# Another split of the PSUM banks in a mixture-of-experts feed-forward: 2 gate, 3 up, 3 down banks, no loop over experts

## The reference, cut to the part that the change touches

1024 rows of width 128 go through 8 experts (hidden width 512) and a shared expert (hidden width 128). Every expert is computed for every row, and the routing weights enter as factors.

## Time and profile before

| what | value |
|---|---|
| time, median of 3 | 1914.89 us (1904.91 to 1918.21) |
| time of the profiled execution | 1904.49 us |
| its span | 1902.6 us |
| TensorE (PE) busy | 1797.7 us, 94% |
| VectorE (DVE) busy | 1532.3 us, 81% |
| ScalarE (ACT) busy | 1107.9 us, 58% |
| GpSimd (POOL) busy | 257.1 us, 14% |

### The profile page before, as it was taken

One profiled execution on the slowest core, in us unless ns is written; L12 is line 12 of the kernel. 1 busy time (PEld: TensorE's weight loads), 2 busy tenths in 40 slices (PEclk: granted clock), 3 DMA queues, 4 the chain that ended last, 5 costly groups with the idle time before them and its releaser, 6 DMA issues.

```text
span 1902.6 us, 31827 instructions
## 1 busy us (share of the span) xinstructions
PE 1797.7 (94%) x9267; PEld 898.4 (47%) x9267; DVE 1532.3 (81%) x2480; ACT 1107.9 (58%) x1354; POOL 257.1 (14%) x321
## 2 busy tenths in 40 slices
PE   3888799999999999999999999999999999998888
PEld 3774344444444444444444444444444444444545
DVE  6876788888888888888878788878787878747776
ACT  3234266666666666666666666665656666675554
POOL 3911497000000000000000000000000000002444
PEclk7988899999999999999999999999999999999999
DMA  4001020000000000000000000000000000000000
GB/s 126 1 11 34 17 67 21 1 0 0 0 0 0 0 0 0 0 0 0 0 0 0 0 0 0 0 0 0 0 0 0 0 0 1 1 1 1 1 7 6
DMA packets 15359, 14.01 MB, mean 7 GB/s; under 512 B 5839, under 2 KB 13779, under 8 KB 14934
## 3 DMA queue, kind: packets, MB, share of 16 engines
q1 hardware_dynamic: 15318, 13.48, 2.4%
HBM read 12.96 MB, written 0.52 MB: 7 GB/s over the span
## 4 chain that ended last, share of the span: by engine, by line
issue 80%; POOL 9%; PE 5%; DVE 4%; ACT 1%; DMA 0%; POOLq 0%; DVEq 0%
PE PS L1323 5%; POOL z_arena L527 3%; POOL w_arena L522 2%; POOL w_arena L518 2%; POOL w_arena L520 2%; DVE w_arena L881 0%; DVE w_arena L874 0%; DVE w_arena L895 0%; DVE st L797 0%; DVE w_arena L865 0%; DMA w_arena<-in_x 0%; DVE w_arena L892 0%; DVE m_arena L889 0%; DVE rs L776 0%; DVE mv L827 0%
## 5 line engine op out<-in xcount | busy, mean ns | idle before, releaser
L655 ACT ACTIVATE p_arena<-PS 128x1024 f16<-128x1024 f32 (+1 forms) x480 | 484.8, 1010 | 546.3 <-PE PS L1323 546.0
L1323 PE MATMUL PS<-a_arena,z_arena 128*128 (+1 forms) x2832 | 746.4, 380 | 3.8 <-DVE a_arena L1009 3.6
L1323 PE MATMUL PS<-p_arena,z_arena 128*128 128x512 f16 x2832 | 747.3, 379 | 1.4 <-ACT p_arena L665 0.3
L1016 DVE TENSOR_TENSOR p_arena<-p_arena 128x1024 f16<-128x1024 f32 (+1 forms) x480 | 581.4, 1211 | 130.3 <-ACT p_arena L658 120.3
L990 DVE TENSOR_REDUCE mxs<-PS 128x512 f32 (+1 forms) x900 | 583.4, 668 | 101.5 <-PE PS L1323 99.0
L658 ACT ACTIVATE p_arena<-PS 128x1024 f32<-128x1024 f32 (+1 forms) x480 | 481.6, 1003 | 0.0
L1323 PEld LDWEIGHTS PS<-a_arena,z_arena 128*128 (+1 forms) x2832 | 275.0, 98 | 332.0 <-DVE a_arena L1009 4.1
L1323 PEld LDWEIGHTS PS<-p_arena,z_arena 128*128 (+1 forms) x2832 | 272.4, 98 | 316.0 <-ACT p_arena L665 8.8
L1323 PE MATMUL PS<-z_arena,a_arena 128*128 (+3 forms) x1024 | 353.0, 362 | 15.2 <-DVE mxs L990 7.8
L527 POOL TENSOR_TENSOR z_arena<-z_arena 128x512 f16<-128x512 f32 x66 | 76.4, 1159 | 1491.6 <-ACT z_arena L717 1491.6
L1323 PEld LDWEIGHTS PS<-z_arena,a_arena 128*128 (+1 forms) x1024 | 98.9, 98 | 154.6 <-DVE mxs L990 25.0
(11 more groups left out here) (245 smaller groups left out, 993.0 us busy)
## 6 DMA issues: line engine op xcount, KB each, us to landing
w_arena<-in_L_ffn_gate_up_w SPq DMA_DIRECT2D x8, 512.0 KB, 3.6
p_arena<-in_ctx SPq DMA_DIRECT2D x2, 1600.0 KB, 8.7
w_arena<-in_L_ffn_down_w SPq DMA_DIRECT2D x8, 256.0 KB, 4.0
a_arena<-in_L_xattn_Wkv SPq DMA_DIRECT2D x1, 1024.0 KB, 5.5
w_arena<-in_x SPq DMA_DIRECT2D x1, 512.0 KB, 4.4
a_arena<-in_L_xattn_Wo SPq DMA_DIRECT2D x1, 512.0 KB, 6.4
p_arena<-in_L_xattn_Wq SPq DMA_DIRECT2D x1, 512.0 KB
out<-m_arena SPq DMA_DIRECT2D x4, 64.0 KB, 1.6
```

What stands on the lines that cost most here:

```text
L655: s.activation(Phi[:, r % 3, 0:w], ps, ACT.Exp, scale=1 / SSC).then_inc(hi_ready, 1)
L1016: v.tensor_tensor(Plo[:, r % 3, 0:w], P32[:, r % 2, 0:w], Phi[:, r % 3, 0:w], ALU.subtract).then_inc(lo_ready, 1)
L1323: return t.matmul(o, l, r, start=start, stop=stop)
```

```diff
+UPS = DOWNS = 3
+DOWN0 = 2 + UPS
...
-            for e in range(4):
+            for e in range(E):
                 expert_act(1, e, e % 2)
-            with act.Fori(2, E // 2) as pair:
-                for par in range(2):
-                    expert_act(1, 2 * pair + par, par)
...
-                v.tensor_scalar(gcl[:, k % RING], PS[:, k % 2], lim, -lim, ALU.min, ALU.max).then_inc(f_clip, 1)
+                v.tensor_scalar(gcl[:, k % RING], PS[:, u % 2], lim, -lim, ALU.min, ALU.max).then_inc(f_clip, 1)
...
-                v.scalar_tensor_tensor(out=hid[:, k % RING], in0=PS[:, 2 + k % RING], scalar=HS / (XS * WS),
+                v.scalar_tensor_tensor(out=hid[:, k % RING], in0=PS[:, 2 + u % UPS], scalar=HS / (XS * WS),
...
-                v.scalar_tensor_tensor(out=acc[:, c, :], in0=PS[:, 6 + bank, 0:P], scalar=share,
+                v.scalar_tensor_tensor(out=acc[:, c, :], in0=PS[:, DOWN0 + n % DOWNS, 0:P], scalar=share,
...
-                if o == 0 and not (isinstance(u, int) and u < 2):
+                if o == 0 and u >= 2:
                     pe.wait_ge(f_clip, u - 1)
-                if o == 1 and not (isinstance(u, int) and u < RING):
-                    pe.wait_ge(f_hid, u + (1 - RING))
+                if o == 1 and u >= UPS:
+                    pe.wait_ge(f_hid, u + 1 - UPS)
                 xh, xl = xfhi[half], xflo[half]
-                bank, c = PS[:, 2 + k % RING if o else k % 2], slice(at, at + P)
+                bank, c = PS[:, 2 + u % UPS if o else u % 2], slice(at, at + P)
...
-                if not (isinstance(n, int) and n < 2):
-                    pe.wait_ge(dn_acc, n - 1)
-                o = PS[:, 6 + odd, 0:P]
+                if n >= DOWNS:
+                    pe.wait_ge(dn_acc, n + 1 - DOWNS)
+                o = PS[:, DOWN0 + n % DOWNS, 0:P]
...
-                    pe.wait_ge(dn_acc, TURNED - 1)
-                    half_turned(1, 6 + TURNED % 2).then_inc(dn_ps, 1)
+                    pe.wait_ge(dn_acc, TURNED + 1 - DOWNS)
+                    half_turned(1, DOWN0 + TURNED % DOWNS).then_inc(dn_ps, 1)
...
-            for e in range(4):
+            for e in range(E):
                 expert_pe(1, e, e % 2)
-            with pe.Fori(2, E // 2) as pair:
-                for par in range(2):
-                    expert_pe(1, 2 * pair + par, par)
```

More of the change, by code:

```diff
@@ L1206, in hidden, with down_acc @@
                     dve.wait_ge(f_lo, u + (1 - RING))
-                v.scalar_tensor_tensor(out=hid[:, k % RING], in0=PS[:, 2 + k % RING], scalar=HS / (XS * WS),
+                v.scalar_tensor_tensor(out=hid[:, k % RING], in0=PS[:, 2 + u % UPS], scalar=HS / (XS * WS),
                                        in1=sil[:, k % RING], op0=ALU.mult, op1=ALU.mult).then_inc(f_hid, 1)
-            def down_acc(n, bank, c, share):
+            def down_acc(n, c, share):
                 dve.wait_ge(dn_ps, n + 1)
-                if not (isinstance(n, int) and n < 2):
+                if n >= 2:
                     dve.wait_ge(dn_acc, n - 1)
-                v.scalar_tensor_tensor(out=acc[:, c, :], in0=PS[:, 6 + bank, 0:P], scalar=share,
+                v.scalar_tensor_tensor(out=acc[:, c, :], in0=PS[:, DOWN0 + n % DOWNS, 0:P], scalar=share,
                                        in1=acc[:, c, :], op0=ALU.mult, op1=ALU.add).then_inc(dn_acc, 1)
             def expert_acc(half, e, t):
-                share = cb[:, half, t, e:e + 1] if isinstance(e, int) else cb[:, half, t, bass.ds(e, 1)]
-                odd = (tile_of(half, e, t) if isinstance(e, int) else t) % 2
-                down_acc(tile_of(half, e, t), odd, HT * half + t, share)
+                down_acc(tile_of(half, e, t), HT * half + t, cb[:, half, t, e:e + 1])
             def tile_dve(half, e, kind, k, t):
@@ L1230, in tile_dve @@
                 elif kind == "shared":
-                    down_acc(shared_tile(half, t), t % 2, HT * half + t, 1 / (HS * WS))
+                    down_acc(shared_tile(half, t), HT * half + t, 1 / (HS * WS))
                 elif kind == "turned":
                     dve.wait_ge(dn_ps, TURNED + 1)
-                    turned(1, 6 + TURNED % 2).then_inc(xfT_v, 1)
+                    turned(1, DOWN0 + TURNED % DOWNS).then_inc(xfT_v, 1)
                     dve.wait_ge(xfT_v, 2)
@@ L1239, in tile_dve @@
                     dve.wait_ge(dn_ps, ROUTED + 1)
-                    v.tensor_copy(lg[:, 1], PS[:, 6 + ROUTED % 2, 0:HT * E].rearrange("p (c e) -> p c e", c=HT)).then_inc(rt_read, 1)
+                    v.tensor_copy(lg[:, 1], PS[:, DOWN0 + ROUTED % DOWNS, 0:HT * E].rearrange("p (c e) -> p c e", c=HT)).then_inc(rt_read, 1)
                     dve.wait_ge(rt_read, 2)
@@ L1294, in _ @@
             shared_dve(1)
-            for e in range(4):
+            for e in range(E):
                 expert_dve(1, e, e % 2)
-            with dve.Fori(2, E // 2) as pair:
-                for par in range(2):
-                    expert_dve(1, 2 * pair + par, par)
             hidden(unit_of(1, E - 1, 3), 1 + 1 + 3)
@@ L1717, in gate_up, with down @@
                 mm(bank, lo[:, c], xh, start=False).then_inc((f_gate, f_up)[o], 1)
-            def down(n, odd, ready, hid_hi, hid_lo, his, los):
+            def down(n, ready, hid_hi, hid_lo, his, los):
                 pe.wait_ge(f_lo, ready)
-                if not (isinstance(n, int) and n < 2):
-                    pe.wait_ge(dn_acc, n - 1)
-                o = PS[:, 6 + odd, 0:P]
+                if n >= DOWNS:
+                    pe.wait_ge(dn_acc, n + 1 - DOWNS)
+                o = PS[:, DOWN0 + n % DOWNS, 0:P]
                 for i in range(len(his)):
@@ L1733, in expert_down @@
                 at = slice(t * P, (t + 1) * P)
-                n = tile_of(half, e, t)
-                down(n, (n if isinstance(e, int) else t) % 2, unit_of(half, e, 3) + 1,
+                down(tile_of(half, e, t), unit_of(half, e, 3) + 1,
                      [hhi[:, par, i, at] for i in range(4)], [hlo[:, par, i, at] for i in range(4)],
@@ L1746, in tile_pe @@
                     at = slice(t * P, (t + 1) * P)
-                    down(shared_tile(half, t), t % 2, UNITS * half + 1, [shi[:, at]], [slo[:, at]], [SDhi], [SDlo])
+                    down(shared_tile(half, t), UNITS * half + 1, [shi[:, at]], [slo[:, at]], [SDhi], [SDlo])
                 elif kind == "turned":
-                    pe.wait_ge(dn_acc, TURNED - 1)
-                    half_turned(1, 6 + TURNED % 2).then_inc(dn_ps, 1)
-                else:
-                    pe.wait_ge(dn_acc, ROUTED - 1)
-                    half_routed(1, 6 + ROUTED % 2).then_inc(dn_ps, 1)
+                    pe.wait_ge(dn_acc, TURNED + 1 - DOWNS)
+                    half_turned(1, DOWN0 + TURNED % DOWNS).then_inc(dn_ps, 1)
+                else:
+                    pe.wait_ge(dn_acc, ROUTED + 1 - DOWNS)
+                    half_routed(1, DOWN0 + ROUTED % DOWNS).then_inc(dn_ps, 1)
             def shared_pe(half):
```

## The result

The changed kernel took 1892.32 us (median) against 1912.49 us for the kernel before in the same comparison: ratio 0.9893, 95% interval 0.9867 to 0.992, so 1.1% faster. Of the nine executions of the changed kernel one took 2707.33 us, at a granted TensorE clock of 0.65 where the other eight had 0.97 to 0.98, and the ratio leaves it out. The profiled execution took 1882.81 us, its span is 1881.0 us.

The account below looks back on a forecast made before the run. The prediction took TensorE's 19.9 us of idle time in the feed-forward as the most to be won, 15.0 us of it waiting for VectorE's accumulation. 1914.9 - 8 + 1 gave about 1907 us, range 1894 to 1917.

Parts of the forecast that it names:

- 8 us saved: Feed-forward: some 10 us from the third down bank's shorter waits, less what comes back where VectorE sets the pace.
- a chance of 0.08: Whole program: the chance given to the changed kernel being faster by over 1%; within 1% had 0.89.
- Where TensorE waits and why: Feed-forward, two tiles per unit: with two down banks, TensorE waits for VectorE's clip (0.69 us), hidden product (0.68), accumulation (0.34).
- How much of each wait goes: TensorE's down-bank waits: a third bank takes about 1.1 us off each, over 17 waits of mean 0.9 us, some 10 us.
- What VectorE gives back: Units with VectorE norm and routing work: VectorE sets the pace, the clip holds the gate, part of some 10 us returns.
- The last four experts as already full: Last four experts, the loop: TensorE idle under a microsecond (39.14 busy of 40 us), so writing it out changes little.
- The ceiling of 19.9 us: Feed-forward, about 1736 to 1896 us: TensorE busy 134.12 of 154 us, so at most 19.9 us can be won.
- The up ring's price of 1 us: Up products, ring of three: up waits a tenth of a microsecond at most, in few units, costing 1 us.
- What the forecast held against itself: Experts 4 to 7: written-out code arrives late and smaller up ring stalls TensorE, 12 us against 5 saved, 1922 us.

## Why the forecast had the direction right and the size wrong

The forecast was 1907 us, from 8 us saved and 1 us lost, with a range from 1894 us; the kernel took 1892.32 us. The forecast set out from 1914.9 us, the median of three executions of the kernel before, where the nine of the comparison have 1912.49 us, so 2.4 us of the difference are not its reasoning. The rest is: it expected 7 us less, and the feed-forward took 20.15 us less, an outcome to which it had given a chance of 0.08. **The main cause of the gain is the third down bank: with it and without it, all else equal, the feed-forward from its first to its last clip took 131.85 and 149.89 us, 18.0 us apart.** Writing out the loop gave 2.1 us more (152.00 to 149.92 us when it was done alone). The miss of 13 us is made of three terms: 7.6 us too little for the first 50 units, 4.5 us for the last 16, which were put at nothing, and 1 us for the up ring.

- **Where TensorE waits and why: right.** The forecast said that two tiles in one unit meet a ring of two banks, and that the bank comes free only after the next clip, hidden product and accumulation on VectorE. With two down banks and the loop written out, the second tile of a pair started 1.22 us after the up product ahead of it (1872.29 and 1873.51 us), 0.15 us behind the end of that accumulation. With three banks it starts after 0.64 us and waits for nothing. TensorE's rows of the changed kernel (start us, us):

```profile
1837.71 0.83 PE L1317 MATMUL PS<-w_arena,z_arena 128*128 128x128 f16 x12
1838.38 0.81 PE L1317 MATMUL PS<-z_arena,w_arena 128*128 128x512 f16 x3
1839.02 0.83 PE L1317 MATMUL PS<-w_arena,z_arena 128*128 128x128 f16 x12
1839.69 2.75 PE L1317 MATMUL PS<-z_arena,w_arena 128*128 128x512 f16 x12
```

  Moving one of the two tiles to the next unit, with two banks kept, gave 10.2 us (152.00 to 141.82 us), which shows the pairing as the mechanism in the plain experts. One detail differs: only where pairs follow each other does the first tile wait, right behind the gate product, as the forecast had it; in a plain expert, with one pair in four units, it is the second tile, behind the up product.

- **How much of each wait goes: the term that failed.** The forecast took 1.1 us off each wait, over 17 waits of mean 0.9 us, and wrote some 10 us. But a mean hides the spread: five of the 17 waits were above 1.1 us (2.04, 1.73, 1.67, 1.57 and 1.38), so a cover of 1.1 us takes 12.1 of the 15.0 us. Two more things were left out. Each wait that goes whole brings some 0.16 us more than its record (shown two points below), and one wait for the same ring of banks, of 1.0 us, stands in another row. Together this makes about 15 us, an estimate from these rows. Measured: with two down banks the stretch up to the 50th clip took 116.16 us, with three 100.53 us, 15.63 us less; the accumulation waits of the whole feed-forward fell from 16.2 us in 20 to 2.0 us in 3. The three that are left show the cover itself. Two of them, before and after (start us, us, idle before):

```profile
1826.88 0.81 PE L1323 MATMUL PS<-z_arena,w_arena 128*128 128x512 f16 x3
1829.36 0.33 PE L1323 MATMUL PS<-w_arena,z_arena 128*128 128x128 f16 x3 [1.67 <-DVE acc L1215]
...
1846.39 0.83 PE L1323 MATMUL PS<-w_arena,z_arena 128*128 128x128 f16 x12 [1.57 <-DVE acc L1215]
```

```profile
1814.90 0.81 PE L1317 MATMUL PS<-z_arena,w_arena 128*128 128x512 f16 x3
1816.57 0.33 PE L1317 MATMUL PS<-w_arena,z_arena 128*128 128x128 f16 x3 [0.86 <-DVE acc L1214]
...
1830.91 0.83 PE L1317 MATMUL PS<-w_arena,z_arena 128*128 128x128 f16 x12 [0.26 <-DVE acc L1214]
```

  The short tile of the shared expert (3 matmuls) waits 0.81 us less, the tile of an expert (12 matmuls) 1.31 us less. That is the spacing by starts of one such tile and one up product, 0.17 + 0.64 and 0.67 + 0.64 us. So the forecast had the right two pieces of work ahead of the wait; its 1.1 us lies between the two sizes that they have.

- **What VectorE gives back: expected 2 us, and no such loss appeared.** The forecast let VectorE set the pace where it norms and routes the other half. From the first to the last clip VectorE was busy for 113.21 of 152.00 us before and for 112.75 of 131.85 us after, 86%; over the whole feed-forward its clips had waited 31.9 us for TensorE, and 15.3 us after the change, so it had the room that the forecast saw. Only a few units beside routing and norm work still take 3.2 to 3.7 us from clip to clip, and they too became no longer.

- **The last four experts as already full: wrong.** The forecast read "39.14 of 40 us busy" as under a microsecond to gain. These units gave 4.50 us: 2.1 us by the written-out loop, 2.4 us by the bank. A busy share hides two things there. In this profile, which models the ends of matmuls, the record of one goes on after the next has started: 12 matmuls of 128 columns take 0.83 us as one group while the next group starts 0.67 us after the first, and three of 512 columns 0.81 us with the next group 0.64 us on, so each wait shows some 0.16 us too short (0.41 us in the row, 0.58 us by the starts). And the loop stretched some tiles from 0.83 to 1.12 or 1.22 us, which counts as busy. The split into 2.1 and 2.4 us goes with the order, loop first: with one tile of each pair moved and the loop kept, these units took 32.29 us, 0.97 us above the 31.32 us, so there the loop can have cost about 1 us. The Trainium skill, Perfetto Trace Analysis, Identifying the Most-Contended Engine, says that matmul busy share is no good measure of how close TensorE is to its roofline, because pipelined instructions look smaller in the trace, and to use the matmul work done against the peak, and the weight loads' busy share, instead. This trace agrees that the share misleads, but in it the records look larger, not smaller: PE's share was 97.6% in these units before, and 12.6% of their time could still go. The weight loads were busy for 20.29 of 35.82 us (57%) before and for 20.01 of 31.32 us (64%) after.

- **The ceiling of 19.9 us: wrong for the same reason.** The forecast took TensorE's idle time for the most that could be won. The first to last clip gave 20.15 us, and TensorE still counted as idle for 5.5 us of it after; its busy time by the records had fallen from 132.12 to 126.36 us for the same matmuls. Start-to-start times give a truer floor: six matmuls of 512 columns and twelve of 128 need 2 x 0.64 + 0.67 = about 1.95 us a unit, and the last 16 units after took 31.32 / 16 = 1.96 us each. There TensorE issues without a gap; before, it was 2.24 us a unit.

- **The up ring's price of 1 us: wrong, it was nothing** (149.92 us with four up banks, 149.89 with three). In the changed kernel no matmul waits for a hidden product, and one weight load does, for 0.2 us; so the bank is free in time, as the forecast's own argument had it.

What the forecast held against itself, code that arrives late and a stalling up ring, did not happen: written out alone the kernel's feed-forward was 2.1 us shorter, and the smaller up ring changed it by 0.03 us.

Not separated: which of the three engines' loops held up the others. All were written out together, and that TensorE's address arithmetic for the expert's weights made the tiles of 1.12 and 1.22 us is an inference from where they lie, not a test. Three down banks beside four up banks were not run, since eight banks don't hold them.

## What to carry to other kernels

Look at what the ring's depth is asked to cover at its densest place, not on the mean: two products in one unit met a ring of two, while an up ring of four had a bank that nobody needed. The Trainium skill, Perfetto Trace Analysis, Matmuls, says that independent groups should rotate through PSUM banks so that evacuation overlaps the next group; this trace agrees, with 18.0 us for one bank more. Here the count had to follow the consumer's order (clip, hidden product, then the accumulation); that this holds for other kernels is not shown. When sizing a wait, compare starts of matmuls with the spacing of an unhindered stretch instead of adding up busy time, and set the added cover against each wait and not against their mean: where it exceeds the wait, the whole wait goes.

## What the runs showed that was not expected

A loop over experts with the expert's index in a register cost 2.1 us in 16 units, about 0.13 us a unit, though its stretch looked 97.6% busy before. The price is not fixed: with one tile of each pair moved, the same units took 32.29 us with the loop, only 0.97 us more than the 31.32 us of the written-out units with three down banks.
